# Graph layers and a gated expert block: the turn between the layers and the first node chain reordered

## The edit

The last blocks of layer 1 are cut otherwise (two tiles instead of three and one), their dense products stand ahead of the last block's transposes, and the second layer's vectors are loaded ahead of the last table store. Some VectorE work (a clear, the first one-hots) stands ahead of the last `own_rows`. Block 1's node chain runs beside block 0's experts, in the same seven stages as the others. On VectorE and ScalarE the roots of the normalisations stand ahead of the stage's one-hots. On TensorE up to five edge chunks stand ahead of the gates' transposes. The second layer's edge chunks are dealt out to the experts accordingly.

```diff
-B1 = [(21, 4), (17, 4), (13, 4), (9, 4), (6, 3), (0, 2), (3, 3), (2, 1)]
-SLOT1 = [0, 0, 0, 0, 0, 0, 0, 3]
+B1 = [(21, 4), (17, 4), (13, 4), (9, 4), (6, 3), (0, 2), (4, 2), (2, 2)]
+SLOT1 = [0, 0, 0, 0, 0, 0, 2, 0]
...
-LATE_TILES = [t for b in (B1[4], B1[6], B1[5]) for t in range(b[0], b[0] + b[1])]
-LEAD_AT = [K2[1] * C + n for n in (0, 3, 6, 9, 11)]
-(CONV, VARIANCE, RSTD, GAIN, X1, X1_RSTD, HNT) = range(7)
+LATE_TILES = [t for b in B1[4:7] for t in range(b[0], b[0] + b[1])]
+LAST_TILES = [t for t in range(B1[7][0], B1[7][0] + B1[7][1])]
+AT_CONV, AT_VARIANCE, AT_RSTD, AT_GAIN, AT_X1, AT_X1_RSTD, AT_HNT = range(1, NE)
+FIRST_REACH = [K2[1] * C * n // 3 for n in (1, 2, 3)] + [K2[1] * C + n for n in (2, 4, 6, 8, 11)]
+def conv_at(k):
+    return AT_CONV + (k == 0)
+def variance_at(k):
+    return AT_VARIANCE + (k == 0)
 def reach(k, e):
     if k == 0:
-        return LEAD_AT[0] * (e + 1) // NE
-    if k == 1:
-        return LEAD_AT[-1] + NE * (e + 1)
-    first = LEAD_AT[-1] + NE * NE
-    return min(OCH, first + (OCH - first) * (NE * (k - 2) + e + 1) // (3 * NE))
-def stage_at(k, what):
-    return what + (2 if k == 1 else 1)
+        return FIRST_REACH[e]
+    second = [FIRST_REACH[-1] + 12, FIRST_REACH[-1] + 24]
+    if k == 1 and e < 2:
+        return second[e]
+    steps, step = 4 * NE - 2, NE * (k - 1) + e - 1
+    return min(OCH, second[1] + (OCH - second[1]) * step // steps)
+FILL = 5
...
# SyncE
-        for b in range(NB1):
-            if K1[b] + 2 >= OG:
-                store_t2(b)
         vectors(1)
+        store_t2(NB1 - 1)
...
# ScalarE (node = k + 1 < NB2 instead of 0 < k < NB2 - 1)
-                if node and e == stage_at(k, RSTD):
+                if node and e == AT_RSTD and k > 0:
                     root(NB1 + 2 * (k + 1) + 1)
...
-            if k == 0:
-                root(NB1 + 3)
-                norm(1, 1)
-                root(NB1 + 4)
-                norm_x1(1)
-                hnT_high(1)
...
# TensorE
-        pe.wait_ge(s_own, 5)
+        pe.wait_ge(s_own, NB1 - 1)
         pe.wait_ge(s_take, OG)
-        apply_second(LATE_TILES[:3])
+        apply_second(LATE_TILES)
         transpose_h(NB1 - 1)
-        pe.wait_ge(s_own, NB1 - 1)
-        apply_second(LATE_TILES[3:])
         second_table(NB1 - 1)
         pe.wait_ge(s_own, NB1)
-        apply_second([B1[-1][0]]).then_inc(s_apply, 1)
+        apply_second(LAST_TILES).then_inc(s_apply, 1)
...
             for m in range(HALF):
                 hidden(k, m, 0, 0, m)
+            fill = min(at + FILL, reach(k, 0))
+            edges(1, at, fill)
+            at = fill
             transpose_gates(k)
...
-            if k == 0:
-                edges(1, at, LEAD_AT[3])
-                transpose_hn(1)
-                edges(1, LEAD_AT[3], LEAD_AT[4])
-                logits(1)
-                at = LEAD_AT[4]
...
# VectorE
+        dve.wait_ge(s_w_lo, PIECES)
+        v.memset(acc[1][:, :, :], 0.0).then_inc(s_acc_clear, 1)
+        onehots(1, 0, AHEAD)
         own_rows(NB1 - 1)
...
-        dve.wait_ge(s_w_lo, PIECES)
-        v.memset(acc[1][:, :, :], 0.0).then_inc(s_acc_clear, 1)
-        dve.wait_ge(s_own, NB1)
...
         block_rstd(B2[0][1], s_stat, NB1 + 1)
-        onehots(1, 0, AHEAD)
         gain_and_shift(1, 0)
...
+                if node and e == AT_RSTD and k > 0:
+                    block_rstd(nn, s_stat, NB1 + 2 * (k + 1) + 1)
+                if node and e == AT_X1_RSTD:
+                    block_rstd(nn, s_stat2, NB1 + 2 * (k + 1) + 2)
                 edges(at, reach(k, e))
...
-                if node and e == stage_at(k, RSTD):
-                    block_rstd(nn, s_stat, NB1 + 2 * (k + 1) + 1)
-                if node and e == stage_at(k, X1_RSTD):
-                    block_rstd(nn, s_stat2, NB1 + 2 * (k + 1) + 2)
...
-            if k == 0:
-                conv(1, 1)
-                clean_conv(B2[1][1])
-                block_stats(B2[1][1], hc)
-                edges(LEAD_AT[0], LEAD_AT[1])
-                block_rstd(B2[1][1], s_stat, NB1 + 3)
-                gain_and_shift(1, 1)
-                relu_and_residual(1, 1)
-                start_x1(1)
-                block_stats(B2[1][1], acc[1])
-                edges(LEAD_AT[1], LEAD_AT[2])
-                block_rstd(B2[1][1], s_stat2, NB1 + 4)
-                edges(LEAD_AT[2], LEAD_AT[3])
-                hnT_low(1)
-                edges(LEAD_AT[3], LEAD_AT[4])
-                logits_less_max(1)
```

More of the change, by code:

```diff
@@ L105 @@
 EARLY_FROM, EARLY_STEPS = 35, 5
-LATE_TILES = [t for b in (B1[4], B1[6], B1[5]) for t in range(b[0], b[0] + b[1])]
-LEAD_AT = [K2[1] * C + n for n in (0, 3, 6, 9, 11)]
-(CONV, VARIANCE, RSTD, GAIN, X1, X1_RSTD, HNT) = range(7)
+LATE_TILES = [t for b in B1[4:7] for t in range(b[0], b[0] + b[1])]
[6 more added lines that the diff above has]
+    return AT_VARIANCE + (k == 0)
 def reach(k, e):
     if k == 0:
-        return LEAD_AT[0] * (e + 1) // NE
-    if k == 1:
-        return LEAD_AT[-1] + NE * (e + 1)
-    first = LEAD_AT[-1] + NE * NE
-    return min(OCH, first + (OCH - first) * (NE * (k - 2) + e + 1) // (3 * NE))
-def stage_at(k, what):
-    return what + (2 if k == 1 else 1)
-for _k in range(1, len(B2) - 1):
-    assert reach(_k, stage_at(_k, CONV)) >= K2[_k + 1] * C, _k
+        return FIRST_REACH[e]
[4 more added lines that the diff above has]
+    return min(OCH, second[1] + (OCH - second[1]) * step // steps)
+for _k in range(len(B2) - 1):
+    assert reach(_k, conv_at(_k)) >= K2[_k + 1] * C, _k
+FILL = 5
 def dense_chunks(i):
@@ L478, in _ @@
                 if i + 1 == min(K1[b] + 4, OG):
-                    store_t2(b) if K1[b] + 2 < OG else None
+                    store_t2(b) if b < NB1 - 1 else None
                 if i + 1 == min(K1[b] + 2, OG):
                     store_h(b)
-        for b in range(NB1):
-            if K1[b] + 2 >= OG:
-                store_t2(b)
         vectors(1)
+        store_t2(NB1 - 1)
         def load_resid(k):
@@ L698, in evict_t2 @@
             act.wait_ge(s_t2, b + 1)
-            if b > 0 and o == 0:
+            if b > 0:
                 act.wait_ge(s_t2_out, 16 * b)
@@ L770, in _ @@
             gates_T(k)
-            node = 0 < k < NB2 - 1
+            node = k + 1 < NB2
             for e in range(NE):
@@ L774, in _ @@
                     hidden_half(k, 4 * e + 2 + m, 1, e, m)
-                if node and e == stage_at(k, RSTD):
+                if node and e == AT_RSTD and k > 0:
                     root(NB1 + 2 * (k + 1) + 1)
-                if node and e == stage_at(k, X1_RSTD):
+                if node and e == AT_X1_RSTD:
                     root(NB1 + 2 * (k + 1) + 2)
-                if node and e == stage_at(k, HNT):
+                if node and e == AT_HNT:
                     hnT_high(k + 1)
@@ L783, in _ @@
                         hidden_half(k, 4 * (e + 1) + m, 0, e + 1, m)
-                if node and e == stage_at(k, RSTD):
+                if node and e == AT_RSTD:
+                    if k == 0:
+                        root(NB1 + 3)
                     norm(1, k + 1)
-                if node and e == stage_at(k, X1_RSTD):
+                if node and e == AT_X1_RSTD:
                     norm_x1(k + 1)
-            if k == 0:
-                root(NB1 + 3)
-                norm(1, 1)
-                root(NB1 + 4)
-                norm_x1(1)
-                hnT_high(1)
-            elif node and stage_at(k, HNT) >= NE:
-                hnT_high(k + 1)
     @block.tensor
@@ L947, in apply_second @@
                 for t in range(DT):
-                    last = apply_dense(t, j, agg_t[:, j, :], j == EARLY_TILES[0], j == B1[-1][0])
+                    last = apply_dense(t, j, agg_t[:, j, :], j == EARLY_TILES[0], j == LAST_TILES[-1])
             return last
@@ L1095, in _ @@
                     last.then_inc(s_y, 1)
-                if node and e == stage_at(k, HNT):
+                if node and e == AT_HNT:
                     logits(k + 1)
-            if k == 0:
-                edges(1, at, LEAD_AT[3])
-                transpose_hn(1)
-                edges(1, LEAD_AT[3], LEAD_AT[4])
-                logits(1)
-                at = LEAD_AT[4]
-            elif node and stage_at(k, HNT) >= NE:
-                transpose_hn(k + 1)
-                logits(k + 1)
     @block.vector
@@ L1651, in _ @@
                     start_acc(k)
-                if node and e == stage_at(k, CONV):
+                if node and e == conv_at(k):
                     dve.wait_ge(s_take, OG + at // C)
                     conv(1, k + 1)
-                if node and e == stage_at(k, VARIANCE):
+                if node and e == variance_at(k):
                     block_stats(nn, hc)
-                if node and e == stage_at(k, RSTD):
-                    block_rstd(nn, s_stat, NB1 + 2 * (k + 1) + 1)
-                if node and e == stage_at(k, GAIN):
+                if node and e == AT_GAIN:
                     gain_and_shift(1, k + 1)
```

(35 more changed lines are left out.)

## The program it belongs to

```python
for W, b, g, be in ((W1, b1, ln_g1, ln_b1), (W2, b2, ln_g2, ln_b2)):
    h_res = h
    xw = h @ W
    norm = dis[row] * ew * dis[col]
    agg = segment_sum(norm[:, None] * xw[row], col) + (dis * dis)[:, None] * xw + b
    h = relu(layernorm(agg, g, be)) + h_res
...
x = x + h                      # h = both layers on layernorm(x)
f = layernorm(x)
w = softmax(f @ Wr + br)       # one gate per node and expert
h = relu(bn1(f @ W1[e] + b1[e]))
h = relu(bn2(h @ W2[e] + b2[e]))
y = h @ Wo[e] + bo[e]
out = x + sum_e(w[:, e] * y[e])
```

## The kernel as it stood

| | us |
|---|---|
| median of 3 runs (1219.57 to 1225.26) | 1221.08 |
| the profiled execution | 1219.34 |
| its span | 1217.5 |
| TensorE busy | 1000.7 (82%) |
| VectorE busy | 821.8 (67%) |
| GpSimd busy | 633.4 (52%) |
| ScalarE busy | 501.1 (41%) |

### Its profile

The page is one execution under the profiler, slowest core; times in us unless marked ns, Lnnn a source line. Parts: engine busy times, 40 slices in busy tenths (PEclk is TensorE's granted clock), DMA queues, the critical chain, the costliest instruction groups (busy, mean ns, idle before and its releaser), DMA issues.

```text
span 1217.5 us, 15825 instructions
## 1 busy us (share of the span) xinstructions
PE 1000.7 (82%) x5203; PEld 811.2 (67%) x5203; DVE 821.8 (67%) x2026; ACT 501.1 (41%) x920; POOL 633.4 (52%) x651
## 2 busy tenths in 40 slices
PE   1482678899999887737939998999899999989898
PEld 0371445566656665526927887888788887878787
DVE  7846477869776755445685776568577766856754
ACT  0434334434331111114525353463545445367565
POOL 3702777777777777532653765467465645500000
PEclk9996799999999998867978998999899999999999
DMA  5214835444334545231331334122322322210000
GB/s 151 70 36 151 268 104 168 121 135 141 105 99 134 171 135 163 87 115 57 88 117 44 88 87 119 50 81 83 108 82 75 104 87 78 70 44 1 1 18 13
DMA packets 69407, 117.16 MB, mean 96 GB/s; under 512 B 11407, under 2 KB 50790, under 8 KB 69326
## 3 DMA queue, kind: packets, MB, share of 16 engines
q0 software_dynamic: 27552, 75.27, 21.3%
q1 hardware_dynamic: 41774, 40.87, 10.5%
HBM read 99.79 MB, written 16.31 MB: 95 GB/s over the span
## 4 chain that ended last, share of the span: by engine, by line
PE 52%; DVE 19%; ACT 10%; issue 7%; DMA 6%; POOL 6%; DVEq 0%; SPq 0%; ACTq 0%; POOLq 0%
PE psH L1020 16%; PE psE L903 12%; PE psY L1020 8%; POOL ring L602 5%; DMA ring<-table,srcs 5%; ACT hid L755 4%; PE psH L925 3%; DVE onehot L1389 3%; PE psY L925 3%; PE psY L930 2%; PE psH L831 2%; ACT hid_hi L758 2%; DVE hid_lo L1605 2%; PE psN L969 1%; DVE agg L1445 1%
## 5 line engine op out<-in xcount | busy, mean ns | idle before, releaser
L602 POOL DMA_INDIRECT ring<-table,srcs x574 | 594.9, 1036 | 361.1 <-PE psE L903 180.3
L903 PE MATMUL psE<-ring,onehot 128*128 128x256 f32 x1148 | 302.6, 396 | 72.3 <-DMA ring<-table,srcs 63.1
L903 PEld LDWEIGHTS psE<-ring,onehot 128*128 128x128 f32 x1148 | 212.1, 194 | 143.2 <-issue 96.0
L1605 DVE TENSOR_TENSOR hid_lo<-hid,hid_hi 128x512 fp32r<-128x512 f32 (+2 forms) x224 | 140.7, 634 | 175.5 <-ACT hid_hi L758 175.0
L755 ACT ACTIVATE hid<-psH,hid_b,hid_s 128x512 f32<-128x512 f32 (+2 forms) x224 | 162.7, 727 | 204.2 <-PE psH L1020 191.0
L1389 DVE TENSOR_SCALAR onehot<-iota,dm,ew 128x128 f32<-128x128 f32 x574 | 159.4, 358 | 0.3 <-DVE agg L1357 0.3
L758 ACT ACTIVATE hid_hi<-hid 128x512 fp32r<-128x512 f32 (+2 forms) x224 | 131.2, 586 | 7.1
L1020 PE MATMUL psY<-w_hi,hid_hi 128*128 128x256 f32 x400 | 121.8, 305 | 14.2 <-DVE hid_lo L1605 14.2
L1020 PE MATMUL psY<-w_hi,hid_lo 128*128 128x256 f32 x400 | 115.3, 288 | 0.0
L1020 PE MATMUL psY<-w_lo,hid_hi 128*128 128x256 f32 x400 | 115.2, 288 | 0.0
L1445 DVE SCALAR_TENSOR_TENSOR agg<-psE,mask_lo,agg 128x256 f32 x82 | 39.3, 480 | 97.7 <-PE psE L903 95.7
(11 more groups left out here) (252 smaller groups left out, 1441.2 us busy)
## 6 DMA issues: line engine op xcount, KB each, us to landing
ring<-table,srcs POOLq DMA_INDIRECT x574, 2.8
acc<-in_L_ffn_W SPq DMA_DIRECT2D x16, 256.0 KB, 3.6
hn<-in_x SPq DMA_DIRECT2D x6, 512.0 KB, 7.5
normed<-hn SPq DMA_DIRECT2D x6, 512.0 KB, 2.9
table<-agg SPq DMA_DIRECT2D x6, 512.0 KB, 5.3
h_res<-resid SPq DMA_DIRECT2D x5, 512.0 KB, 4.8
h_res<-normed SPq DMA_DIRECT2D x4, 512.0 KB, 5.5
mid<-table SPq DMA_DIRECT2D x1, 2048.0 KB, 14.4
```

Source lines behind the costliest of these rows:

```text
L602: p.indirect_dma_start(ring[:, m % RING, :], None, table[layer], bass.IndirectOffsetOnAxis(ap=srcs[:, col:col + 1], axis=0)).then_inc(s_ga ...
L903: q.matmul(psE[:, m % 2, 0:D], onehot[:, mc % RING, :], ring[:, mc % RING, :], start=c == 0, stop=c == C - 1).then_inc(s_used, 1)
L1605: v.tensor_tensor(hid_lo[l][:, m, 0:w], hid[:, m, 0:w], hid_hi[l][:, m, 0:w].bitcast(F32), ALU.subtract).then_inc(s_hid_lo, 1)
```

## A guess before measuring

Where the change acts, TensorE was taken not as the limit but as idle for serial node chains in three places. Sum: 1221 - 13 (turn) - 15 (first block) - 8 (later blocks) = 1185 us, range 1172 to 1203.

## Measured

The kernel now needs 4.5% less time.

The changed kernel took 1169.22 us (median of 4 runs, 1162.92 to 1170.58); the kernel before, beside it, 1223.11 us (1219.57 to 1225.26). The ratio is 0.9552, 95% interval 0.9508 to 0.9596: about 54 us less. The profiled execution took 1170.58 us with a span of 1168.7 us, against 1217.5 us of span before.

A forecast was written before the change was run, and what follows sets the result against it.

The forecast's parts named there:

- turn: Between the layers: products under the last block's chain, vectors loaded before the store, one-hots out of the chain; about -13 us.
- first block: Second block's lone 29.9 us node chain put beside the first block's experts, less a 15 us charge: about -15 us.
- later blocks: At later block borders, roots ahead of one-hots and five edge chunks ahead of the gates return about 8 us.
- the charge for hiding it: First block: 15 us, for 21 gathers behind a ring of 14 (some 26 us) and VectorE stretching the last five experts.
- the nine one-hots: At the turn: nine one-hots (2.39 us) taken out of the chain behind the conv give the rest of -13 us.
- The forecast's way to slower: First block starves on gathers and VectorE, clock halves, its 50 us grow by over 43, to about 1230 us; slower: 0.03.

## Review

### Why the prediction was right about the direction and too small

The forecast was 1185 us (1172 to 1203); the kernel took 1169.22 us, 2.8 us under the range. The direction held. The sum was -36 us (turn -13, first block -15, later blocks -8); between the two traces it was -11.1, -5.1 and -35.2. So the later blocks gave 27 us more than forecast and the other two terms 12 us less; the misses partly cancel.

**The main cause.** The largest single part of the gain is the move of two short root computations on VectorE, six steps of about 0.2 us each, ahead of a stage's one-hots (ScalarE's own root keeps its place in its list): 15.9 us over blocks 1 to 4 when it alone is undone in the changed kernel (14.5 us in the whole kernel), and 13.9 us there when it alone is put into the kernel before, which then took 1203.47 instead of 1222.02 us. Before, ScalarE stood 4.55 us ahead of its normalisation, with VectorE at one-hots that nobody needed yet (TensorE's next edge products came 7 us after the last of them), and TensorE's next hidden products waited 1.75 us for the activations queued behind it. The change cut that wait to 1.97 us, at two stages in each of blocks 1 to 4. Block 5 carries a node chain with the same roots but no edge chunks, so there are no one-hots to stand ahead of them: it took 79.3 us before, 79.2 after and 79.3 with the roots undone.

**The step that failed: the later blocks were put at 8 us.** The forecast expected early roots and early chunks to return idle time at the block borders. It read the term from one border, a window in which TensorE idled 6 of 20 us, and from no block as a whole. Over blocks 1 to 4 TensorE idled 26.7 us, in waits of up to 2.6 us, inside each block, at the root stages and the expert behind them, as well as at the borders; 5.1 us are left. The two parts that the forecast named are worth 24.6 us in these blocks (422.3 us with both undone, 397.7 with both): that mechanism was right and its size three times too small. The larger part, 15.9 us, is lost again when the roots alone are undone, and with it TensorE's waits inside the blocks come back (7.4 us for ScalarE's activations, 8.9 us for VectorE), which the forecast had not added up.

The other 10.6 of the 35.2 us, which no term had, stay when both parts are undone, and 8.3 of them are busy time: the same products ran at a granted clock of 0.98 there, against 0.96 before the change.

**Five edge chunks ahead of the gates** brought 12.8 us in the whole kernel (1182.06 us without them): 6.5 us in blocks 1 to 4, where TensorE otherwise waits 1.8 us at each border for VectorE's low halves of the hidden activations (7.3 us in all), and 4.9 us in block 0, for a reason that the forecast had not seen. There they are the first chunks used of the second layer, and GpSimd's gathers had filled the ring; GpSimd stood 5.82 us with them and 11.29 us without, so the whole row of gathers went on earlier.

**The first block was put at 15 us and gave 5.1.** The lone chain of 29.9 us (block 1's node chain, alone behind block 0) did leave, but the charge for hiding it beside block 0's experts was about 25 us, not 15. The gathers that it needs were sized nearly right at 26 us: 22 stood behind the first 13, the first of them at 552.06 and the last at 579.00, 26.9 us on. The last one's landing, 2.90 us, was left out; TensorE took its chunk up at 582.03. The rest of the charge lies between there and block 1's first hidden products at 630.35, and was not taken apart to the end. There TensorE waited 4.9 us once for ScalarE, whose list had the chain's normalisation ahead of the hidden activations, and 4.8 us for VectorE in three waits. With the chain alone again the kernel lost only 3.7 us (5.0 us in block 0), and with the chain beside the experts but no early chunks block 0 took 86.5 us, no better than the 86.8 of before: hiding the chain paid only as far as the gathers came in time.

**The turn between the layers was put at 13 us and gave about 9**: undone alone 9.1 us by the medians and 8.7 in the trace. The 11.1 between the first two traces are partly chance, as the old turn took 40.6 to 44.7 us in three traces. Two sizes were off. The second layer's conv came 16.4 us after layer 1's last edge group instead of the 15 that the forecast needed, against 26.4 before. And the nine one-hots, taken out of the chain behind the conv, gave back 1.1 us, not 2.4, because ScalarE's normalisation (1.09 us) had run beneath them all along.

**The forecast's way to slower**, block 0 starved of gathers and at half clock until it loses more than the 43 us that chain and turn give up, was there in part (the granted clock was 0.80 between 580 and 600 us), but block 0 came out 5.1 us shorter.

**Open.** The cause of those 10.6 us is not shown. Idle time makes 2.4 of them, with 2.6 us less in block 1, whose chain now runs one stage earlier, and no less in blocks 2 to 4. The 8.3 us of busy time go with the granted clock, and most of its rise did not need the waits removed: with both parts undone TensorE idled 24.3 us, nearly the 26.7 of before, at a clock of 0.98; with the roots alone put into the kernel before it idled 15.7 us, and the clock of these blocks stayed at 0.96. What is left is the different dealing out of the edge chunks, or chance in when the clock falls. Each is one trace, and no run separates the two.

### What to carry to other kernels

Where engines run fixed lists, look in every engine's list for long work that nobody needs yet, standing ahead of short work that another engine waits for; six steps of 0.2 us moved ahead of 2.5 us of one-hots and adds were worth more here (14.5 us) than hiding a 30 us chain (3.7 to 5 us). Size such a term over whole stages, as length less busy time, and not from the worst 20 us; and read the granted clock of these stages beside it, since busy time can shrink too, here for a reason that idle time did not explain. Hiding a serial chain beside other work costs what it pushes aside: take the supply (here gathers behind a ring of 14) and the queue of every engine that it passes through.

### What the runs showed of the hardware

Layer 1 up to its last edge group ended between 505.64 and 513.46 us in five traces that have the same layer 1. That scatter is as large as several of the effects here; the turn behind it took 33.6 us in all five.

The granted clock can fall after very little, and need not. In the changed kernel at block 2's border TensorE waited 0.58 us and ran 16 narrow logits products; the first twelve hidden products behind them then took 5.32 us, at a granted clock of 0.50 (1.2 GHz). At block 3's border, after a wait of 0.64 us and the same 16 products, the clock was 1.00 (2.4 GHz) and the same twelve took 2.84 us:
```profile
733.01 5.32 PE psH L1017 x12
...
832.18 2.84 PE psH L1017 x12
```
What decides between the two is not shown. So one block of one trace carries 2 to 3 us of chance, and sums over blocks say more than single blocks.

The first of a block's two roots is dear for its size on ScalarE. A table load stands ahead of it, in each of blocks 0 to 5 (here block 3 of the changed kernel):
```profile
874.28 1.28 ACT L673 ACT_TABLE_LOAD   x1
875.58 0.30 ACT L673 ACTIVATE brstd<-bmv,eps 128x4 f32<-128x4 f32 x1
```
The Trainium skill, page "ScalarE: Activation LUTs", section "What ACT_TABLE_LOAD costs", gives about 1283 ns for the load and a drain of about 1380 ns besides. The load agrees with the 1.28 us of this trace; a drain of that length does not show here, since the instructions before and behind stand within 0.02 us of the load.
